# Two-layer graph network on one core: h of a tile in PSUM, x1 in SBUF, group sums in two PSUM banks

### What is the reference?

```python
h = jnp.maximum(_layernorm(x, axis=-1), 0.0)
x = x + segment_sum((h @ weight)[src] * edge_weight[:, None], dst)
h = jnp.maximum(_layernorm(x, axis=-1), 0.0)
x = x + relu(segment_sum((h @ W)[src] * edge_weight[:, None], dst) + b)
```

### What was edited?

`ht` (h in float32) becomes two PSUM banks, 2 and 3, one for each parity of tile, instead of three buffers in SBUF. x1 is written over `xt` in SBUF instead of over the projection's PSUM bank, and what reads x1 reads it there; the projection's bank is free once x1 is made (`s_x1`) instead of once the tile is finished (`s_pair`). The groups' sums use PSUM banks 0 and 1 in turn instead of 0 to 3, and the wait ahead of a group's matmuls is for the evacuation of the group two before it. A fallback path that these inputs do not take uses `stage` where it used `ht`.

```diff
--- before.py
+++ after.py
@@ -119,7 +119,6 @@
 
         hot3 = part(4 * GC * P // 2).bitcast(bf16).rearrange("p (b c m) -> p b c m", b=4, c=GC)
         xt = part(3 * D).rearrange("p (b d) -> p b d", b=3)
-        ht = part(3 * D).rearrange("p (b d) -> p b d", b=3)
         pair_words = part(3 * D)
         pair = pair_words.bitcast(f16).rearrange("p (b d) -> p b d", b=3)
         out_t = pair_words.rearrange("p (b d) -> p b d", b=3)
@@ -148,6 +147,7 @@
 
         ps = ctx.enter_context(nc.psum_tensor("ps", [P, 8, D], f32))
         places = ps[:, 5, 0:3 * WIN].rearrange("p (a j) -> p a j", a=3)
+        ht = ps[:, 2:4, :]
         turned = [ps[:, 2 * k:2 * k + 2, :].rearrange("p a b -> p (a b)") for k in range(3)]
 
 
@@ -576,13 +576,13 @@
                                scale=1.0 / SCALE ** 2).then_inc(s_std, 1)
 
             def relu_tile(n, b, stored, bank=None):
-                bank = 6 + (b if bank is None else bank)
+                par = b if bank is None else bank
                 act.wait_ge(s_shift, n + 1)
                 act.wait_ge(s_pair, START + n - 1)
                 if stored is not None:
                     act.wait_ge(s_hst[b], stored)
-                act.activation(ht[:, b, :], ps[:, bank, :], ACT.Relu, bias=shift[:, b, 0:1], scale=rstd[:, b, 0:1])
-                act.activation(pair[:, b, 0:D], ps[:, bank, :], ACT.Relu, bias=shift[:, b, 0:1],
+                act.activation(ht[:, par, :], xt[:, b, :], ACT.Relu, bias=shift[:, b, 0:1], scale=rstd[:, b, 0:1])
+                act.activation(pair[:, b, 0:D], xt[:, b, :], ACT.Relu, bias=shift[:, b, 0:1],
                                scale=rstd[:, b, 0:1]).then_inc(s_h, 1)
 
             act.sem_inc(s_evac, START)
@@ -599,7 +599,7 @@
                                 g = l * GROUPS + bl * GB + q
                                 act.wait_ge(s_sum, START + g + 1)
                                 act.wait_ge(s_fold, START + g - 1)
-                                act.activation(agg[:, q % 2, :], ps[:, q, :], ACT.Copy).then_inc(s_evac, 1)
+                                act.activation(agg[:, q % 2, :], ps[:, q % 2, :], ACT.Copy).then_inc(s_evac, 1)
                                 if take and l == 0 and q == (0 if last and m else 1):
                                     std_tile(n, m)
                                     if not (last and m):
@@ -689,9 +689,9 @@
 
             def bank_free(l, t):
                 if l == 0:
-                    pe.wait_ge(s_pair, START + t - 1)
+                    pe.wait_ge(s_x1, START + t - 1)
                 else:
-                    pe.wait_ge(s_pair, START + TILES)
+                    pe.wait_ge(s_x1, START + TILES)
                     pe.wait_ge(s_out, START + t - 1)
 
             def project(l, n, b):
@@ -705,11 +705,11 @@
                         g = l * GROUPS + bl * GB + q
                         pe.wait_ge(s_rows[q], 16 * GC * (l * BLOCKS + bl + 1))
                         pe.wait_ge(s_hot3, START + g + 1)
-                        pe.wait_ge(s_evac, START + g + 1 - GB)
+                        pe.wait_ge(s_evac, START + g - 1)
                         for c in range(GC):
                             for part_ in range(2):
                                 last = nc.tensor.matmul(
-                                    ps[:, q, :], hot3[:, q, c, :],
+                                    ps[:, q % 2, :], hot3[:, q, c, :],
                                     rows[:, q * GC + c, part_ * D:(part_ + 1) * D],
                                     start=(c == 0 and part_ == 0), stop=(c == GC - 1 and part_ == 1))
                         last.then_inc(s_sum, 1)
...
@@ -894,9 +894,9 @@
                 if step == 1:
                     dve.wait_ge(s_proj, START + n + 1)
                     dve.wait_ge(s_ld[0][buf], loaded)
-                    nc.vector.tensor_tensor(ps[:, 6 + b, :], xt[:, buf, :], ps[:, 6 + b, :], ALU.add).then_inc(s_x1, 1)
+                    nc.vector.tensor_tensor(xt[:, buf, :], xt[:, buf, :], ps[:, 6 + b, :], ALU.add).then_inc(s_x1, 1)
                     dve.wait_ge(s_x1, START + n + 1)
-                    nc.vector.bn_stats(stats[:, buf, 0, :], ps[:, 6 + b, :]).then_inc(s_bn, 1)
+                    nc.vector.bn_stats(stats[:, buf, 0, :], xt[:, buf, :]).then_inc(s_bn, 1)
                     dve.wait_ge(s_bn, n + 1)
                     dve.sem_inc(s_aggr_go, 1)
                     nc.vector.bn_aggr(mv[:, buf, 0, :], stats[:, buf, 0, :]).then_inc(s_mv, 1)
@@ -909,11 +909,11 @@
                                                    ).then_inc(s_shift, 1)
                 if step == 3:
                     dve.wait_ge(s_h, n + 1)
-                    nc.vector.tensor_tensor(pair[:, buf, D:2 * D], ht[:, buf, :], pair[:, buf, 0:D],
+                    nc.vector.tensor_tensor(pair[:, buf, D:2 * D], ht[:, b, :], pair[:, buf, 0:D],
                                             ALU.subtract).then_inc(s_lo, 1)
 
-                    nc.vector.scalar_tensor_tensor(out=xt[:, buf, :], in0=ht[:, buf, :], scalar=1.0 / SCALE,
-                                                   in1=ps[:, 6 + b, :], op0=ALU.mult, op1=ALU.add).then_inc(s_pair, 1)
+                    nc.vector.scalar_tensor_tensor(out=xt[:, buf, :], in0=ht[:, b, :], scalar=1.0 / SCALE,
+                                                   in1=xt[:, buf, :], op0=ALU.mult, op1=ALU.add).then_inc(s_pair, 1)
 
             def finish_second(n, b, buf, loaded, stored, step):
                 if step == 1:
...
```

More of the change, by code:

```diff
@@ L758, in _ @@
                         pe.wait_ge(g_eq, n + 1)
-                        nc.tensor.matmul(ps[:, 0, :], eqw, ht[:, 0, :], start=True, stop=True).then_inc(g_sum, 1)
+                        nc.tensor.matmul(ps[:, 0, :], eqw, stage[:, 0].rearrange("p k n -> p (k n)"), start=True, stop=True).then_inc(g_sum, 1)
                     def gen_tile(t, b):
@@ L1048, in _ @@
                         dve.wait_ge(g_rows, 16 * n + 16)
-                        nc.vector.tensor_tensor(ht[:, 0, :], rows[:, 0, 0:D], rows[:, 0, D:2 * D], ALU.add)
+                        nc.vector.tensor_tensor(stage[:, 0].rearrange("p k n -> p (k n)"), rows[:, 0, 0:D],
+                                                rows[:, 0, D:2 * D], ALU.add)
                         nc.vector.tensor_scalar(eqw, eq, weight, None, ALU.mult).then_inc(g_eq, 1)
```

### What does the profiler show before the change?

One profiled execution on the slowest core, in us unless ns is written; L12 is line 12 of the kernel. 1 busy time (PEld: TensorE's weight loads), 2 busy tenths in 40 slices (PEclk: granted clock), 3 DMA queues, 4 the chain that ended last, 5 costly groups with the idle time before them and its releaser, 6 DMA issues.

```text
span 2242.8 us, 29579 instructions
## 1 busy us (share of the span) xinstructions
PE 1713.3 (76%) x7465; PEld 959.5 (43%) x7465; DVE 868.6 (39%) x2859; ACT 471.1 (21%) x810; POOL 1641.3 (73%) x1727
## 2 busy tenths in 40 slices
PE   1077888877788878888866688888887878887787
PEld 0044444444444444444433444444444444444443
DVE  8622344443444444434442233333332333323333
ACT  7411222222222222222221111111111111111111
POOL 6677777777777777777737777777777777777774
PEclk9987798899988998789887888888988998989889
DMA  9877788788887887788847777777777777777774
GB/s 311 275 210 209 238 251 245 243 248 250 249 243 244 250 251 244 243 248 250 247 153 224 209 228 228 237 238 237 237 229 236 237 237 237 228 238 237 237 237 154
DMA packets 185266, 529.83 MB, mean 236 GB/s; under 512 B 31354, under 2 KB 33844, under 8 KB 185242
## 3 DMA queue, kind: packets, MB, share of 16 engines
q0 software_dynamic: 133120, 436.31, 65.8%
q1 hardware_dynamic: 52122, 93.25, 11.7%
HBM read 478.24 MB, written 51.20 MB: 236 GB/s over the span
## 4 chain that ended last, share of the span: by engine, by line
PE 33%; POOL 25%; issue 19%; DMA 15%; DVE 5%; DVEq 1%; ACT 1%; SPq 0%; POOLq 0%; ACTq 0%
POOL rows L450 25%; PE ps L711 18%; DMA rows<-h_dram,idx_now 14%; PE ps L686 9%; PE ps L722 7%; DVE scratch L944 1%; DVE stats L797 1%; DVE aggT L967 1%; DVE scratch L815 1%; DMA scratch<-in_x_dram 1%; DVEq L944 0%; DVE stats L899 0%; DVE ps L897 0%; DMA h_dram<-scratch 0%; ACT wmat L503 0%
## 5 line engine op out<-in xcount | busy, mean ns | idle before, releaser
L450 POOL DMA_INDIRECT rows<-h_dram,idx_now x1664 | 1582.2, 951 | 547.1 <-issue 498.8
L711 PE MATMUL ps<-rows,scratch 128*128 128x512 f16 x3328 | 959.6, 441 | 338.1 <-DMA rows<-h_dram,idx_now 321.2
L711 PEld LDWEIGHTS ps<-rows,scratch 128*128 128x128 bf16 x3328 | 351.7, 113 | 824.9 <-issue 552.1
L944 DVE SCALAR_TENSOR_TENSOR scratch<-ps,relT,w 128x126 bf16<-128x126 f32 x1676 | 466.3, 341 | 458.8 <-PE ps L711 407.0
L722 PEld LDWEIGHTS ps<-fold,scratch 128*128 128x128 f32 x3328 | 484.0, 213 | 236.3 <-ACT scratch L602 128.2
L722 PE MATMUL ps<-fold,scratch 128*128 128x42 f32 x3328 | 466.7, 295 | 129.5 <-DVE aggT L967 125.1
L602 ACT ACTIVATE scratch<-ps 128x512 f32<-128x512 f32 x416 | 247.5, 595 | 1424.6 <-PE ps L711 1424.6
L686 PE MATMUL ps<-wmat,scratch 128*128 128x512 f32 x752 | 368.4, 635 | 0.0
L967 DVE TENSOR_TENSOR aggT<-aggT,ps 128x168 f32 x416 | 134.3, 323 | 201.4 <-PE ps L722 200.9
L686 PEld LDWEIGHTS ps<-wmat,scratch 128*128 128x128 f32 x752 | 144.8, 203 | 148.8 <-issue 148.8
L897 DVE TENSOR_TENSOR ps<-scratch,ps 128x512 f32<-128x512 f32 x49 | 34.1, 696 | 360.4 <-PE ps L686 360.4
(11 more groups left out here) (68 smaller groups left out, 262.1 us busy)
## 6 DMA issues: line engine op xcount, KB each, us to landing
rows<-h_dram,idx_now POOLq DMA_INDIRECT x1664, 3.8
scratch<-in_x_dram SPq DMA_DIRECT2D x24, 512.0 KB, 5.1
h_dram<-scratch SPq DMA_DIRECT2D x24, 512.0 KB, 4.1
scratch<-in_x_dram SPq DMA_DIRECT2D x48, 256.0 KB, 4.4
h_dram<-scratch SPq DMA_DIRECT2D x48, 256.0 KB, 3.7
y_dram<-scratch SPq DMA_DIRECT2D x48, 256.0 KB, 4.6
scratch<-y_dram SPq DMA_DIRECT2D x48, 256.0 KB, 4.7
out_dram<-scratch SPq DMA_DIRECT2D x48, 256.0 KB, 4.0
```

Of the source, the lines that this page charges most:

```text
L450: pool.indirect_dma_start(out=rows[:, k, :], out_offset=None, in_=h_dram[l][:, :], in_offset=bass.IndirectOffsetOnAxis(ap=idx_now[:, m, k: ...
L711: last = nc.tensor.matmul(ps[:, q, :], hot3[:, q, c, :], rows[:, q * GC + c, part_ * D:(part_ + 1) * D], start=(c == 0 and part_ == 0), st ...
L944: last = nc.vector.scalar_tensor_tensor(out=hot3[:, q, k, 0:3 * WIN].rearrange("p (a j) -> p a j", a=3), in0=places, scalar=relT[:, bass.d ...
```

### How fast was the old version?

| | before |
| --- | --- |
| time, median of 3 runs | 2240.55 us (2235.56 to 2247.27) |
| the profiled execution's own time | 2244.36 us |
| its span in the profile | 2242.8 us |
| PE busy | 1713.3 us (76%) |
| DVE busy | 868.6 us (39%) |
| ACT busy | 471.1 us (21%) |
| POOL busy | 1641.3 us (73%) |
| mean granted TensorE clock | 0.878 |

### Did it help?

New time over old: 0.998, so close to no change.

The kernel after takes 2235.27 us (median of 20 runs, 2231.78 to 2243.71), the kernel before 2240.82 us (20 runs beside them, 2235.56 to 2247.47). The ratio is 0.998, with a 95% interval of 0.997 to 0.9989: the medians differ by 5.55 us, and by the interval the gain is 2.5 to 6.7 us: clear of the noise, under 0.5%.

What follows compares the result with a forecast made beforehand. The prediction took GpSimd's indirect gathers to bound the first layer; two of three parts cost nothing and the subtraction's stretch goes, so 2240.5 less 5 gives about 2236 us, between 2227 and 2244 us.

Steps and rivals of the forecast that it cites:

- GpSimd's gathers bound the kernel where the change acts: First graph layer: GpSimd's indirect gathers set the time, 1.260 us a gather against 1.253 us in the second layer.
- Two group banks instead of four, with the wait two groups back, cost nothing: Groups' matmuls on TensorE: the wait for the evacuation two groups before is met when reached, so no cost.
- x1 in SBUF changes nothing on the path: VectorE's add and batch statistics (699 ns): both hide behind the gathers, except in the layer's last few us.
- Freeing the projection's bank earlier meets no wait: Projection's PSUM bank: its earlier freeing meets no wait that the forecast sees; no size given.
- The subtraction costs 5 to 6 us, not 15: First layer's subtraction, 693 ns a tile: h in PSUM removes the gather stretch, 5 to 6 us; 15 if in every tile.
- the means of the two layers: Gathers of both layers: mean difference 0.007 us times 832 gathers bounds the saving at 5 to 6 us.
- the one stretched gather: Gather beside a subtraction: 1.26 us where the next took 0.95; 0.31 us in all 49 tiles would be 15 us.
- The sum: Whole kernel: 2240.5 us less 5, about 2236 us.
- most tiles lose less than 0.31 us: First layer's 49 tiles: the layers' means say most lose less than 0.31 us to the subtraction.
- The way to the other side, 2262 us: Adds and statistics on x1 stretch gathers, 0.3 us each in 49 tiles, less 5 us; slower by over 0.5%: 0.04.

### Why was the prediction right?

The main cause of the measured outcome is that the first layer's subtraction (h minus its float16 half, 128x512, in each tile) stopped holding up GpSimd's gathers once h lay in PSUM. The 831 steps between the first layer's gathers took 1046.37 us before and 1041.16 us after, 5.2 us less, and the kernel went from 2240.82 to 2235.27 us; nothing outside that stretch gained half a microsecond. Of the 5.2 us, 4.3 are the stretch of 16 gathers that started while the subtraction ran. That it is the operand's place was shown by adding 419 such subtractions: 2282.39 us with both operands in SBUF, 2236.54 us with one of them in PSUM.

- **GpSimd's gathers bound the kernel where the change acts.** Right. A gather starts every 1.253 us, 0.95 us of work and 0.30 us of issue, and whatever stretches one moves the end: with 419 subtractions from SBUF added, 47.2 us of stretch made the kernel 45.9 us longer than with the same 419 reading one operand from PSUM.
- **Two group banks instead of four, with the wait two groups back, cost nothing.** Right, as closely as the times tell. With this part alone the kernel took 2241.28 us against 2240.6, ratio 1.0 (0.9989 to 1.0012).
- **x1 in SBUF changes nothing on the path.** Right. After the change 23 gathers started inside the add that writes x1 and 13 inside its statistics (by the limits of 0.04 us from the start and 0.14 us from the end), and none was stretched; the add reads one SBUF and one PSUM operand, the statistics read one operand. The second activation, which now reads x1 from SBUF, went from 770 to 798 ns, hidden. With x1 in SBUF but h there too, the kernel was slower than before (2246.70 us): x1 in SBUF is free only because h left it, since the operation that makes the second layer's x reads both.
- **Freeing the projection's bank earlier meets no wait.** Right as far as the profile shows: the projection's matmuls had 0.0 us of idle time in front of them before and after, and the idle time of their weight loads is put down to issue alone.
- **The subtraction costs 5 to 6 us, not 15.** Right in size, and by the means of the two layers rather than by the one stretched gather. The sum took 5 us off and gave 2236 us; measured is 2235.27. Summed over the timeline of before, 17 gathers of the first layer were stretched by 4.4 us in all, 4.3 of it beside the subtraction; the rest is the first gather, which takes 1.12 us after the change too. A further 0.9 us was one gather that waited for TensorE (1.19 us idle instead of 0.30); no such wait is in the trace after, but one of 1.74 us is in the run with 419 subtractions from PSUM, so it is not put down to the change. The difference of the two layers' means, from which the 5 to 6 us were taken, holds this wait too: that the sum came so close, within 1 us of the measured time, is in part luck. The words that most tiles lose less than 0.31 us hid how it is spread: of 46 subtractions beside gathers 16 stretched one, by 0.02 to 0.51 us, and 30 cost nothing, as a gather has to start while the subtraction runs.
- **The way to the other side, 2262 us, by adds and statistics that now stretch gathers.** It did not happen, for the reason in the third point. Its own sum was also off: 0.3 us for each of two operations in 49 tiles is 29.4 us, and 2240.5 + 29.4 - 5 is 2265 us and not 2262. The nearest thing was h left in SBUF with x1 there too, where two operations of each tile have two SBUF operands: the first layer's gathers took 10.7 us longer than the second's, against 5.0 before, and the kernel 2246.70 us.

The Trainium skill, "SBUF — State Buffer", section "Who interferes with whom", says that a VectorE instruction with two SBUF inputs contends with a GpSimd instruction that reads SBUF, that one with at most one SBUF input outside the 2-port modes does not, and that issue order decides who is blocked. The traces agree: of the gathers that started well inside the subtraction 16 of 16 were stretched before and 0 of 22 after, and where a gather started 0.02 us into the subtraction it was the subtraction that took longer, 0.74 instead of 0.68 us. The same section tells of a probe in which a tensor_tensor did not stall a DMA, and infers as the reason that descriptor generation needs the write interface; for the indirect gathers here the measurement says otherwise (152 of 152 stretched beside the added subtractions), and the measurement decides.

### What carries over to other kernels?

Where GpSimd issues indirect gathers back to back and they set the time, look in the timeline for gathers longer than the median and ask what VectorE runs beside them. An operation with two SBUF inputs costs time there that its own row of the profile does not show. Here 419 added ones of 0.68 us cost 0.109 us of kernel time each, and with one input in PSUM they cost nothing measurable, though they took as long. When a layout change touches several operations, count for each whether it ends with two SBUF inputs, since moving x1 to SBUF with h still there made a second one, and 2246.70 us.

### What did the runs show of the hardware?

- The hold-up goes by what is running when a gather starts. A gather that started 0.06 us into the subtraction took 1.45 us instead of 0.95; one that started 0.02 us into it took 0.94, and the subtraction then took 0.74 us instead of 0.68. A gather under way is not lengthened: of the 419 subtractions added from SBUF, 300 began over 0.03 us after a gather had started, and none of these gathers took 0.96 us or more.
- A held gather ends 0.82 to 0.83 us behind the end of the VectorE operation (607.04 against 606.21 us where it started 0.06 us into it, 1015.65 against 1014.83 where it started 0.25 us into it), and a second such operation that follows at once does not hold it longer (it ended at 305.35 us against the first one's end at 304.53, with the second running until 305.12).
- The cost follows the phase of the two streams: the same added subtractions stretched gathers by 31.5 us in the first layer and 15.7 in the second, 0.15 and 0.075 us each. Why the phases differ was not tried.
